# Step size, B and C of a selective scan: the product turned round, its token halves in two column tiles

**Trace summary.** How to read it: one execution, slowest core, us unless ns; L and a number is a source line. 1 busy time by engine, 2 the same in 40 slices (tenths; PEclk the granted TensorE clock), 3 DMA queues, 4 the chain that set the end, 5 groups by cost and what they waited for, 6 DMA issues and landing times.

```text
span 1797.7 us, 24269 instructions
## 1 busy us (share of the span) xinstructions
PE 1702.6 (95%) x8725; PEld 944.7 (53%) x8725; DVE 1148.6 (64%) x2232; ACT 892.4 (50%) x1091; POOL 412.0 (23%) x423
## 2 busy tenths in 40 slices
PE   4689899999999999999999999999999999999988
PEld 3255554555545555456545565455554565555643
DVE  6879585656754666546865568555675467652675
ACT  4657354555255544455634644455535554545442
POOL 0303402134022321132220430213302232113220
PEclk9789999999999999999999999999999999999999
DMA  6203410233112331132301341023311233113201
GB/s 204 90 0 105 137 33 18 89 106 130 39 50 74 109 103 39 72 99 90 96 20 71 123 138 37 18 90 112 123 39 66 76 97 104 33 48 100 70 24 47
DMA packets 124077, 140.22 MB, mean 78 GB/s; under 512 B 52259, under 2 KB 101475, under 8 KB 123950
## 3 DMA queue, kind: packets, MB, share of 16 engines
q1 hardware_dynamic: 109902, 103.18, 18.0%
q0 software_dynamic: 12288, 34.68, 5.8%
q10 hardware_dynamic: 1760, 0.71, 0.2%
HBM read 78.52 MB, written 60.01 MB: 77 GB/s over the span
## 4 chain that ended last, share of the span: by engine, by line
PE 75%; DVE 9%; issue 5%; DMA 4%; ACT 3%; another core or an unknown queue 2%; POOL 2%; SPq 0%; DVEq 0%; POOLq 0%; ACTq 0%
PE bank L1599 71%; POOL rows L482 1%; PE bank L1767 1%; PE bank L1825 1%; DVE bn L915 1%; DMA rows<-d_y,rank 1%; DMA d_y<-buf_b 1%; PE bank L1902 1%; DVE res L1262 1%; DVE res L1260 1%; POOL d_scan L465 1%; DMA rows<-d_scan 1%; DMA x_even<-in_x 1%; ACT res L645 1%
## 5 line engine op out<-in xcount | busy, mean ns | idle before, releaser
L1599 PE MATMUL bank<-buf_a,win_hi 128*128 128x512 f16 x1536 | 461.5, 382 | 8.3 <-DVE buf_a L987 8.1
L1599 PE MATMUL bank<-buf_a,win_lo 128*128 128x512 f16 x768 | 293.2, 382 | 0.0
L1599 PE MATMUL bank<-buf_b,w_hi 128*128 128x512 f16 x960 | 288.3, 382 | 2.3 <-DVE buf_b L987 2.3
L1599 PEld LDWEIGHTS bank<-buf_a,win_hi 128*128 128x128 f16 x1536 | 150.7, 99 | 183.6 <-issue 13.6
L465 POOL DMA_INDIRECT d_scan<-rows,rank x128 | 125.5, 980 | 345.9 <-ACT rows L650 303.3
L1599 PE MATMUL bank<-buf_b,w_lo 128*128 128x512 f16 x480 | 183.0, 381 | 0.0
L1599 PE MATMUL bank<-buf_a,w_hi 128*128 128x512 f16 x576 | 171.3, 379 | 1.8 <-DVE x_odd L1230 1.7
L482 POOL DMA_INDIRECT rows<-d_y,rank x128 | 124.5, 973 | 136.9 <-DMA d_y<-buf_b 98.9
L1599 PEld LDWEIGHTS bank<-buf_b,w_hi 128*128 128x128 f16 x960 | 93.9, 99 | 112.3 <-DVE buf_b L987 3.0
L1599 PEld LDWEIGHTS bank<-buf_a,win_lo 128*128 128x128 f16 x768 | 75.7, 99 | 92.2 <-issue 2.8
L1599 PE MATMUL bank<-gate,w_out 128*128 128x512 f32 x256 | 120.3, 603 | 1.1 <-DVE gate L1339 1.1
(11 more groups left out here) (254 smaller groups left out, 3163.9 us busy)
## 6 DMA issues: line engine op xcount, KB each, us to landing
rows<-d_scan SPq DMA_DIRECT2D x16, 1092.0 KB, 5.7
d_y<-buf_b SPq DMA_DIRECT2D x64, 256.0 KB, 2.2
work<-in_x SPq DMA_DIRECT2D x24, 512.0 KB, 4.5
d_gram<-rows SPq DMA_DIRECT2D x32, 260.0 KB, 2.5
x_even<-in_x SPq DMA_DIRECT2D x16, 512.0 KB
x_odd<-in_x SPq DMA_DIRECT2D x16, 512.0 KB
out_x<-x_even SPq DMA_DIRECT2D x16, 512.0 KB, 2.6
out_x<-x_odd SPq DMA_DIRECT2D x16, 512.0 KB, 2.6
```

Source lines behind the costliest of these rows:

```text
L1599: return eng.matmul(out, lhsT, rhs, start=start, stop=stop, skip_group_check=True, **kw)
```

**Old kernel.**

- time, median of 3: 1782.38 us (1779.83 to 1783.09)
- profiled execution, its own time: 1799.47 us
- its span in the profile: 1797.7 us
- TensorE matmul busy: 1702.6 us, 95%
- VectorE busy: 1148.6 us, 64%
- ScalarE busy: 892.4 us, 50%
- GpSimd busy: 412.0 us, 23%
- mean granted TensorE clock: 0.986

**Computes.**

```python
xf = jax.nn.silu(conv1d(silu(in_proj(x)), dw_w) + dw_b)     # (8, 512, 1024)
x_h = _gather_last(xf.reshape(Bsz, heads, d_head, N), perm)
dbc = (jnp.einsum('oc,bcn->bon', dbc_w, xf) + dbc_b[None, :, None]).reshape(Bsz, heads, 1 + 2 * S, N)
dt = jax.nn.softplus(dbc[:, :, 0])
B_t = dbc[:, :, 1:1 + S]
C_t = dbc[:, :, 1 + S:]
# dt, B_t, C_t gathered by perm, then scanned
y_h = _selective_scan(x_h, dt, A, B_t, C_t, Dparam)
```

**Change tried.** The weights, padded from 34 to 64 columns, are now what TensorE loads, and 512 tokens stream through. The first half of the tokens goes to partitions 0 to 63 of bank 0, the second to partitions 64 to 127. The result has channels of the product on partitions, so ScalarE copies the bank to a free part of `res`, and four TensorE transposes bring it back to bank 0 with tokens on partitions; they stand behind three pieces of the input projection after the last `tokens`. The bias is added per head, in two instructions.

```diff
-        w_dbc = sb("w_dbc", [P, KC, HEADS * J])
+        w_dbc = sb("w_dbc", [P, KC, 64])
+        dbc_cols = res[:, 2, 0:HALF]
@@ ScalarE, after tok_evac(m, 2)
+                wait(eng, "dbc_mm", m, 1)
+                act(dbc_cols, ps[0][:, :], ACT.Copy).then_inc(s["dbc_ev"], 1)
@@ VectorE
-                wait(eng, "dbc_mm", m, 1)
-                dbc = rows4[:, :, :, DH:ROW]
-                TT(dbc, ps[0][:, 0:NT * HEADS * J].rearrange("p (t h j) -> p h t j", t=NT, h=HEADS),
-                   bdbc_sb[:, :].rearrange("p (h j) -> p h j", h=HEADS).unsqueeze(2).broadcast_to([P, HEADS, NT, J]),
-                   ALU.add).then_inc(s["sp_z"], 1)
-                wait(eng, "sp_z", m, 1)
+                wait(eng, "dbc_tp", m, 1)
+                for h in range(HEADS):
+                    TT(rows4[:, h, :, DH:ROW].rearrange("p (a b) j -> p a b j", a=2),
+                       ps[0][:, :].rearrange("p (b a j) -> p a b j", b=4, a=2)[:, :, :, h * J:(h + 1) * J],
+                       bdbc_sb[:, h * J:(h + 1) * J].unsqueeze(1).unsqueeze(1).broadcast_to([P, 2, 4, J]),
+                       ALU.add).then_inc(s["sp_z"], 1)
+                wait(eng, "sp_z", m, HEADS)
@@ TensorE, tokens(k)
-                    for t in range(NT):
-                        lhsT = conv_out[:, k % 2, t * P:(t + 1) * P]
-                        ins = mm(ps[0][:, t * HEADS * J:(t + 1) * HEADS * J], lhsT, w_dbc[:, k, :],
-                                 k == 0 and t == 0, k == KC - 1)
-                        if k == KC - 1 and t == NT - 1:
-                            ins.then_inc(s["dbc_mm"], 1)
+                    for half in range(2):
+                        ins = mm(ps[0][64 * half:64 * half + 64, :], w_dbc[:, k, :], conv_out[:, k % 2, half * HALF:(half + 1) * HALF],
+                                 k == 0, k == KC - 1)
+                    if k == KC - 1:
+                        ins.then_inc(s["dbc_mm"], 1)
@@ TensorE
+                def dbc_rows():
+
+                    wait(eng, "dbc_ev", m, 1)
+                    for b in range(4):
+                        ins = eng.transpose(ps[0][:, b * P:(b + 1) * P], dbc_cols[:, b * P:(b + 1) * P], ident)
+                    ins.then_inc(s["dbc_tp"], 1)
...
                 tokens(3)
-                filler(5)
+                piece(3)
+                dbc_rows()
+                piece(17)
```

More of the change, by code:

```diff
@@ L209, in build @@
             l0_done l0_evac l0_add_pool l0_add_dve in_done in_evac out_done out_evac out_add l2_done l2_add l3_done l3_add
-            conv_pad conv_mac conv_act tok_mm tok_ev dbc_mm sp_z sp_dve sp_act row_ready scattered0 scattered1 scanrows0 scanrows1
+            conv_pad conv_mac conv_act tok_mm tok_ev dbc_mm dbc_ev dbc_tp sp_z sp_dve sp_act row_ready scattered0 scattered1 scanrows0 scanrows1
             fac_mv fac_mm fac_arg fac_exp fac_gam fac_pq fac_8 fac_diag fac_tp fac_ptq mm_m m_ev dh_mm h_zero h_st y_mm y_ev y_out0 y_out1 y_in00 y_in01 y_in10 y_in11
@@ L219, in build @@
                    l2_done=8, l2_add=8, l3_done=8, l3_add=8,
-                   conv_pad=1, conv_mac=3 * KC, conv_act=KC, tok_mm=KC, tok_ev=KC, dbc_mm=1, sp_z=1,
+                   conv_pad=1, conv_mac=3 * KC, conv_act=KC, tok_mm=KC, tok_ev=KC, dbc_mm=1, dbc_ev=1, dbc_tp=1, sp_z=HEADS,
                    sp_dve=10, sp_act=2, row_ready=1, scattered0=16 * NT, scattered1=16 * NT, scanrows0=16, scanrows1=16,
@@ L2060 @@
         "woutt": g["L1_conv_out_proj_w"].T,
-        "wdbct": g["L1_conv_dbc_w"].T,
+        "wdbct": np.pad(g["L1_conv_dbc_w"].T, ((0, 0), (0, 64 - HEADS * J))),
         "w2t": g["L2_conv_weight"].T,
```

**Estimate beforehand.** TensorE was taken as the bound, with the step-size chain beside it; 1.4 us of waiting plus 0.5 us of TensorE work per image, times 8, gave 1797 us, or 1786 with partial overlap, weighed to 1791 us, range 1778 to 1800.

**After the run.** Change in run time: +0.94%.

The changed kernel took 1797.61 us (median of 5, 1796.36 to 1805.25), the kernel before 1782.38 us: ratio 1.0094, 95% interval 1.0074 to 1.0114. It is slower by 15 us.

The account below looks back on a forecast made before the run.

Parts of the forecast that it names:

- main case: Whole kernel: both halves of the new product run one after the other, about 1.9 us more per image, 1797 us.
- the cost of the new product: TensorE at the product: 0.1 us lost per group, four transposes about 0.5 us; +0.9 us per image at worst.
- the slack: Before the first scan sums: step-size rows and masks end at 588.90 us, TensorE starts the sums at 590.42, 1.5 us spare.
- The two halves run one after the other, a group takes 1.9 us, nothing saved: TensorE at the product: two pairs of 0.96 us each replace 16 instructions of 1.81 us, 0.1 us lost per group.
- The chain comes 3.4 us later if the halves run one after the other: Bias add to masks: waiting for transposes and three pieces delays it 3.4 us, giving 1.4 us of new waiting per image.
- Only 0.9 us later if they overlap: Bias add to masks: with whole overlap the last product starts 1.7 us earlier, so the delay stays within the slack.
- 1.5 us of slack: Masks to first scan sums: the step-size rows could come 1.5 us later before TensorE has to wait.
- the case of whole overlap: TensorE at the product: a group takes 0.96 us and TensorE keeps 0.65 us per image, 1777 us; no chance given.
- the strongest way to 1777 us: Strongest argument for a faster kernel: halves overlap wholly, 0.65 us kept per image; faster by over 0.2% had chance 0.17.

**Why the time came out and its mechanism only in part.**

The forecast was slower, 1791 us, with 1797 us for its main case; 1797.61 us was measured. The direction and the cause, a chain that misses its slack, held. Three terms of the sum did not: the cost of the new product, the slack and the clock. Their errors cancelled, and that the time came out so near is luck.

**The main cause.** The bias add that starts the step-size chain came 4.52 us after the last product instead of 2.01 us, because the four transposes stood behind three pieces of the input projection that nobody needed yet. The chain's end is what TensorE waits for at the first scan sums: 2.2 us in a loop image, 18.0 us in all, where the kernel before did not wait in a loop image. With only the four transposes moved ahead of those three pieces the kernel took 1779.2 us, 18 us less than the changed kernel and 0.29% less than the kernel before (interval 0.15% to 0.42%). With the old product kept and only its signal raised 2.85 us later it took 1818.5 us, 34 us more than before. So a delay of the chain is enough to make the loss, and the new product with its copy and transposes, ordered well, is a small gain.

**"The two halves run one after the other, a group takes 1.9 us, nothing saved": wrong.** A group took 1.01 us, against 1.86 us when both halves were put into one column tile: the tiles work side by side, here for float32 products whose halves each take two instructions. The Trainium skill, page "TensorE: Matmul & The Clock Gate", section "Part 3: Packing small matmuls — row/col tiling", states that matmuls in different 32-column strips run at the same time and puts three of them at 2.38 times; the trace agrees, with 1.84 times for two tiles of 64 columns. TensorE's own work per image (the period of an image less waits and clock losses) fell by 1.9 us (209.2 to 207.3), where the forecast had it rise by 0.5 to 0.9. Even for halves one after the other the removed work was put too high: the forecast took 1.81 us, read off the last of an image's four old groups, for each of them, and the other three took 1.70.

**"The chain comes 3.4 us later if the halves run one after the other": right. "Only 0.9 us later if they overlap": too little.** With both halves in one column tile the add came 5.37 us after the last product, 3.36 us later than before. With two tiles the part from product to add is still 2.5 us longer, and only 1.2 us of it came back from earlier groups: the add came 1.3 us later. The forecast had 1.7 us come back. Each group saved about 0.6 us from one start to the next, as the old group was 1.70 us where it followed other work directly and the new one starts 0.1 us later, and 0.6 us of the 1.8 us of three groups was spent waiting for the last convolved chunk (0.83 us instead of 0.25).

**"1.5 us of slack": too much.** The forecast read it from one trace, an execution 17 us over the median. In a second trace of the kernel before, close to the median, it was 0.97 us in the same image and 0.9 in the mean of the loop images. The cause is the chain itself: from the bias add to the end of the masks it took 22.71 us in the mean in the first trace and 23.25 in the second, with no edit between them. In the changed kernel it took 23.62; this further 0.4 us is no more than two executions of one kernel differ by, and whether the change causes it was not tried. So the case of whole overlap, given as the strongest way to 1777 us, ends with the sums later, not 0.65 us earlier: 1.2 us gained, 2.5 and 0.4 lost, 0.9 of slack. Counted from an image's first product the sums start after 45.6 us instead of 44.8.

**What no term had: the clock.** In three of the changed kernel's six loop images the wait at the sums is followed by 3.4 or 6.8 us at half clock (1.2 GHz), 1.1 us lost per image on average; in the second trace of the kernel before, no loop image had any. When 1.95 us of superfluous matmuls were put ahead of the wait, the kernel took 1794.0 us, not longer, and these stretches vanished. The windows of the changed kernel around the sums that start at 1015.42 us after a wait of 2.29 us (window, PE busy, granted clock, DMA) show it:

```profile
969.00:1016.00 47.00, 43.88 (x219) 1.00 0.26 89
1016.00:1020.00 4.00, 4.00 (x16) 0.62 0.19 70
1020.00:1024.00 4.00, 4.00 (x22) 0.95 0.94 277
```

A stretch like this is not peculiar to the change. The first trace of the kernel before has one such stretch in its loop images, behind a wait of 2.10 us at another place; the granted clock was 0.57 from 384 to 388 us:

```profile
384.03 1.81 PE L1825 MATMUL bank<-cst,x_even 128*128 128x128 f32 x8 [2.10 <-DVE x_even L1508]
```

**The balance.** Per loop image: waits +3.1 us (2.2 of them at the sums, 0.6 ahead of the last product, the rest mostly for gathered rows), clock +1.1, own work −1.9: +2.3 us. That is 14 us in the six loop images, against 12.4 us between the spans of the two traces and 15 us between the medians. The forecast's main case really costs more than it was given: with both halves in one column tile the kernel took 1817.7 us, 20 us over the 1797 us that were worked out for it, 4.3 us per image over the kernel before (own work 1.6, waits 2.2, clock 0.6) instead of 1.9. A wrong case with a price too low met the right time, which is luck.

**What to carry to other kernels.**

A cheaper product gained nothing here while its result took a longer way to the place where the engine waits for it. Put the steps that feed a long chain through other engines ahead of filler work that can run at any time, and measure the chain's slack in more than one trace before spending it. Two float32 products of 64 weight columns, one for each half of the PSUM partitions, took 1.01 us here, where one float32 product of 128 weight columns with 512 streamed columns took 0.96 us, so such a pair can be taken as one in time. Price a new wait of TensorE above its length: here each wait of 2.2 us came with 1.1 us lost at half clock in the mean.

**What the runs showed of the hardware.**

- Two float32 column tiles overlapped almost wholly: four instructions of 512 columns in 1.01 us in two tiles of 64 columns, 1.86 us in one.
- Waits of 1.8 to 3.5 us in an otherwise full TensorE were in several cases followed by 3.4 or 6.8 us at half clock, in others not. With eight such waits at the first scan sums the mean clock of the timed runs was 0.979 to 0.985 in the changed kernel, and 0.978 to 0.980 with the old product and its signal late, against 0.985 to 0.989 in the kernel before.
- One profiled execution of the kernel before was 17 us over its median, with 2.8 to 4.6 us of waits in each loop image where another had 1.3 to 1.6. Why is open.
- From the bias add to the end of the masks, a chain over VectorE, ScalarE, GpSimd and DMA, nearly the same instructions took 22.6 to 25.2 us in the loop images of the seven traces. Why is open.
